# First tile of two out-projections begun inside the last attention pair, two weight blocks loaded there

## The edit

Heads 0 to 13 (those of the other pairs) of the out-projection's tile 0 are issued inside the attention block, into bank 5, at the slots that a table names: so many heads before the slot's weighted sum (in layer 0's slot 3 before `C` 1), so many at the slot's end. The last pair's small groups use banks 2 to 4 instead of 2 to 5. In the out-projection tile 0 has heads 14 and 15 left. Layer 1's tiles alternate between banks 5 and 4, its transposed norms use banks 6 and 7. Layer 0's first two 1 MB ternary weight blocks are loaded during the last pair.

```diff
+OUT_BANK, OUT_FROM = 5, (("C", 1), ("S", 2))
+HEADS_AHEAD = (
+    {(7, 3): (2, 0), (7, 4): (0, 1), (7, 5): (0, 1), (7, 6): (0, 1), (7, 7): (0, 2),
+     (8, 0): (0, 2), (8, 1): (0, 2), (8, 2): (1, 2)},
+    {(7, 1): (0, 1), (7, 2): (0, 1), (7, 3): (0, 1), (7, 4): (0, 1), (7, 5): (0, 1),
+     (7, 6): (0, 1), (7, 7): (0, 2), (8, 0): (0, 2), (8, 1): (0, 2), (8, 2): (1, 1)},
+)
+EARLY_HEADS = 2 * (PAIRS - 1)
...
+        def load_w12(sp, n):
+            sp.dma_start(wraw[:, n % 2, :], w["w12"][n]).then_inc(w12_loaded[n % 2], 16)
...
+        def project_head(t, h, bank):
+            for i, (a, c) in enumerate(((ctx_hi, u_hi), (ctx_hi, u_lo), (ctx_lo, u_hi))):
+                last = nc.tensor.matmul(ps[:, bank, :], a[:, h, t * P:(t + 1) * P], c[:, h, :],
+                                        start=(h == 0 and i == 0), stop=(h == H - 1 and i == 2))
+            return last
...
+            last_banks = {}
+            for it, slots in ((PAIRS - 1, range(4 if layer == 0 else 0, B)), (PAIRS, range(3))):
+                for s in slots:
+                    for g in TENSOR[layer][s]:
+                        if g[0] == "S" or g[0] == "K" and g[1] >= 2 and it < PAIRS:
+                            last_banks[it, g] = 2 + len(last_banks) % 3
...
+                        sp.wait_ge(split_lo, nth(PAIRS - 1, 2, 1))
+                        load_w12(sp, 0)
                         iteration(PAIRS - 1)
+                        sp.wait_ge(group_done, nth_group(PAIRS - 1, ("U", 0)))
+                        load_w12(sp, 1)
...
+                    def out_ahead(n):
+                        for h in itertools.islice(heads, n):
+                            if h == 0:
+                                wait_bank(pe, PAIRS - 1, OUT_FROM[layer], OUT_BANK)
+                                pe.wait_ge(sum_out, nth(PAIRS - 2, B, 1))
+                                pe.wait_ge(group_out, nth_group(PAIRS - 2, last_u))
+                            project_head(0, h, OUT_BANK)
...
                     def iteration(p, slots=range(B)):
                         for s in slots:
+                            ahead_n, behind_n = HEADS_AHEAD[layer].get(
+                                (p, s) if isinstance(p, int) else None, (0, 0))
                             for g in TENSOR[layer][s]:
+                                if g == (("C", 1) if (layer, s) == (0, 3) else ("S", s)):
+                                    out_ahead(ahead_n)
...
+                            out_ahead(behind_n)
...
-                for n in range(2 * WC):
-                    if n >= 2:
-
-                        sp.wait_ge(wused, n - 1)
-                    sp.dma_start(wraw[:, n % 2, :], w["w12"][n]).then_inc(wload[n % 2], 16)
+                for n in range(2, 2 * WC):
+                    sp.wait_ge(wused, n - 1)
+                    load_w12(sp, n)
...
-                    for h in range(H):
...
+                    for h in range(EARLY_HEADS if t == 0 else 0, H):
+                        last = project_head(t, h, OUT_BANK + t % 2)
                     last.then_inc(done, 1)
...
+                project(0)
                 pe.wait_ge(summed, 1)
                 nc.tensor.matmul(ps[:, 7, 0:2], ones[:, :], asum2, start=True,
                                  stop=True).then_inc(total, 1)
-                for t in range(6):
+                for t in range(1, 6):
                     project(t)
...
-                            tile(t, t % 2)
+                            tile(t)
                         if t >= 2:
-                            norm_turn(pe, m, t - 2, 4 + t % 2, m.high, banks=2)
+                            norm_turn(pe, m, t - 2, 6 + t % 2, m.high, banks=2)
```

More of the change, by code:

```diff
@@ L12 @@
+import itertools
 from contextlib import ExitStack
@@ L494, in flamingo @@
         abs_loaded = [sem(f"ternary_part_loaded{i}") for i in range(2)]
+        w12_loaded = [sem(f"o0_w_loaded{i}") for i in range(2)]
+        def load_w12(sp, n):
+            sp.dma_start(wraw[:, n % 2, :], w["w12"][n]).then_inc(w12_loaded[n % 2], 16)
         taken = sem("attention_taken")
@@ L598, in pair_of, with bank_at, sums_ps, wait_bank @@
                 return p if g in this or (g[0] == "K" and g[1] >= 2) else p + 1
+            def bank_at(p, g):
+                return last_banks.get((p, g), bank_of[g]) if isinstance(p, int) else bank_of[g]
             def bank(p, g):
[L601 to L609, removed]
+                return ps[:, bank_at(p, g), :]
+            def sums_ps(pair, s, slot):
+                it = pair if s + 3 == slot else pair + 1
+                return bank(it, ("S", slot))[:, 0:2 * S].rearrange("p (h n) -> p h n", h=2)
+            def wait_bank(eng, p, g, bank_no=None):
+                it, i = p, groups.index(g)
+                bank_no = bank_at(p, g) if bank_no is None else bank_no
                 while True:
-                    it = p if i >= 0 else p - 1
+                    i -= 1
+                    if i < 0:
+                        it, i = it - 1, len(groups) - 1
                     if isinstance(it, int) and it < -1:
                         return
-                    if runs(it, here[i]):
+                    if bank_at(it, groups[i]) == bank_no and runs(it, groups[i]):
                         break
-                    i -= 1
-                last = here[i]
+                last = groups[i]
                 if last[0] == "S":
@@ L871, in _ @@
                     gone = []
+                    heads = iter(range(EARLY_HEADS))
+                    def out_ahead(n):
[5 more added lines that the diff above has]
+                            project_head(0, h, OUT_BANK)
                     def iteration(p, slots=range(B)):
                         for s in slots:
+                            ahead_n, behind_n = HEADS_AHEAD[layer].get(
+                                (p, s) if isinstance(p, int) else None, (0, 0))
                             for g in TENSOR[layer][s]:
+                                if g == (("C", 1) if (layer, s) == (0, 3) else ("S", s)):
+                                    out_ahead(ahead_n)
                                 if first(p) and g in gone:
@@ L941, in sums_high @@
                         nc.scalar.activation(ctx_hi[:, ds(2 * p, 2), s * S:(s + 1) * S],
-                                             sums_ps(slot), ACT.Copy,
+                                             sums_ps(p, s, slot), ACT.Copy,
                                              scale=1.0 / (P_SCALE * KV_SCALE)).then_inc(sum_high, 1)
@@ L1067, in sums_low @@
                         nc.vector.scalar_tensor_tensor(
-                            ctx_lo[:, ds(2 * p, 2), s * S:(s + 1) * S], sums_ps(slot),
+                            ctx_lo[:, ds(2 * p, 2), s * S:(s + 1) * S], sums_ps(p, s, slot),
                             1.0 / (P_SCALE * KV_SCALE),
@@ L1349, in middle @@
             added = sem("o0_added")
-            wload = [sem(f"o0_w_loaded{i}") for i in range(2)]
             wused = sem("o0_w_used")
@@ L1496, in add @@
                     dve.wait_ge(done, t + 1)
-                    nc.vector.scalar_tensor_tensor(x_sb[:, t, :], ps[:, 5 + t % 2, :],
+                    nc.vector.scalar_tensor_tensor(x_sb[:, t, :], ps[:, OUT_BANK + t % 2, :],
                                                    gscaled[:, 0:1], x_sb[:, t, :],
@@ L1510, in ternary @@
                     g, c = n // WC, n % WC
-                    dve.wait_ge(wload[n % 2], 16 * (n // 2 + 1))
+                    dve.wait_ge(w12_loaded[n % 2], 16 * (n // 2 + 1))
                     if n >= 1:
@@ L1887, in _, with tile @@
                 def _(pe):
[L1888 to L1895, removed]
+                    def tile(t):
+                        for h in range(EARLY_HEADS if t == 0 else 0, H):
+                            last = project_head(t, h, OUT_BANK - t % 2)
                         last.then_inc(done, 1)
@@ L1917, in add @@
                         dve.wait_ge(done, t + 1)
-                        nc.vector.scalar_tensor_tensor(x_sb[:, t, :], ps[:, t % 2, :],
+                        nc.vector.scalar_tensor_tensor(x_sb[:, t, :], ps[:, OUT_BANK - t % 2, :],
                                                        gscaled[:, 1:2], x_sb[:, t, :],
@@ L1944, in _ @@
                     for t in range(NT):
-                        norm_high(act, m, t, 4 + t % 2)
+                        norm_high(act, m, t, 6 + t % 2)
         def ffn1():
```

## What the kernel has to compute

```python
# x: (8, 112, 512), ctx_512: (8, 375, 128); 16 heads, K = 128
def xattn(hidden_q, kv_c, Wq, w_kc_q, w_kc_kv, W_qr, W_kr, Wo):
    q_hk = (hidden_q @ Wq.T).reshape(B, S, H, K)
    q_big = jnp.einsum('bshk,hkq->bshq', q_hk, w_kc_q)      # layer 0: rope on q_big
    ...
    attn = jax.nn.softmax(jnp.einsum('bhsr,bhlr->bhsl', q_r, k_r), axis=-1)
    ctx_c = jnp.einsum('bhsl,bld->bhsd', attn, kv_r)
    ctx_lat = jnp.einsum('bhsd,hkd->bhsk', ctx_c, w_kc_kv)
    return ctx_lat.transpose(0, 2, 1, 3).reshape(B, S, H * K) @ Wo.T   # the out-projection

x = x + tanh(g_xattn[0]) * xattn0(layernorm(x), ctx_512, ...)
x = x + tanh(g_ffn[0]) * ternary_ffn(layernorm(x), w1, b1, w2, b2)   # quantised weights
x = x + tanh(g_xattn[1]) * xattn1(layernorm(x), ctx_512, ...)
x = x + tanh(g_ffn[1]) * ffn(layernorm(x), W0, bias0, W1, bias1)
```

## Baseline

| | |
|---|---|
| median of 3 runs | 1037.68 us (1036.01 to 1040.25) |
| the profiled execution: time, span | 1040.03 us, 1038.0 us |
| mean granted TensorE clock | 0.984 |
| TensorE busy | 957.6 us, 92% |
| VectorE busy | 664.6 us, 64% |
| ScalarE busy | 528.3 us, 51% |
| GpSimd busy | 519.8 us, 50% |
| layer 0's out-projection | first matmul at 431.4 us, last at 512.3 us |
| layer 1's out-projection | first matmul at 852.3 us, last at 927.8 us |

### One profiled run, no edit

The page is one execution under the profiler, slowest core; times in us unless marked ns, Lnnn a source line. Parts: engine busy times, 40 slices in busy tenths (PEclk is TensorE's granted clock), DMA queues, the critical chain, the costliest instruction groups (busy, mean ns, idle before and its releaser), DMA issues. The chain is left out here.

```text
span 1038.0 us, 19579 instructions
## 1 busy us (share of the span) xinstructions
PE 957.6 (92%) x6132; PEld 567.3 (55%) x6141; DVE 664.6 (64%) x1180; ACT 528.3 (51%) x1238; POOL 519.8 (50%) x652
## 2 busy tenths in 40 slices
PE   3679999999999999799989899999999979989998
PEld 1335555556565555444444567767777644444443
DVE  4788778787878777388677666676667643423012
ACT  2255666666666656400377267777677752116400
POOL 4477777676877777304224356666666641200000
PEclk9899999999999999999999899999999999999999
DMA  8213223131324211352020210222202014005001
GB/s 250 65 38 115 69 85 102 52 114 55 117 54 114 63 38 49 120 190 100 3 80 31 85 62 28 71 71 71 64 12 65 1 41 184 9 1 172 0 31 40
DMA packets 30344, 75.56 MB, mean 73 GB/s; under 512 B 4967, under 2 KB 11239, under 8 KB 28126
## 3 DMA queue, kind: packets, MB, share of 16 engines
q1 hardware_dynamic: 24706, 66.31, 20.4%
q10 hardware_dynamic: 5596, 8.70, 3.0%
HBM read 63.98 MB, written 3.68 MB: 65 GB/s over the span
## 5 line engine op out<-in xcount | busy, mean ns | idle before, releaser
L1222 POOL TENSOR_SCALAR scratch<-scratch,rinv 112x375 f32<-112x375 f32 x256 | 154.4, 616 | 139.3 <-DVE rinv L1062 139.3
L925 ACT ACTIVATE scratch<-ps,mxn 112x375 f32<-112x375 f32 x256 | 144.0, 570 | 36.5 <-DVE mxn L1057 35.0
L1057 DVE TENSOR_REDUCE mxn<-ps 112x2 f32<-112x750 f32 x128 | 119.6, 935 | 41.9 <-PE ps L718 41.4
L1203 POOL TENSOR_TENSOR scratch<-scratch 128x448 f32<-128x448 f32 x64 | 110.6, 1738 | 42.3 <-DVE scratch L1080 27.1
L772 PE MATMUL ps<-xnT,scratch 128*128 128x448 f16 x576 | 124.1, 363 | 6.5 <-DVE scratch L1136 3.6
L759 PE MATMUL ps<-scratch,kvn_hi 125*128 125x224 f16 x768 | 120.0, 261 | 5.3 <-DVE scratch L1102 2.3
L1214 POOL TENSOR_TENSOR scratch<-scratch 128x375 f16<-128x375 f32 x128 | 115.3, 901 | 10.9
L744 PEld LDWEIGHTS ps<-ident,scratch 112*125 112x125 f32 x768 | 100.9, 189 | 35.4 <-issue 26.7
L744 PE MATMUL ps<-ident,scratch 112*125 112x112 f32 x768 | 105.4, 273 | 9.3 <-DVE scratch L1125 9.2
L1125 DVE TENSOR_TENSOR scratch<-ps,scratch 125x672 f16<-125x672 f32 x128 | 108.7, 849 | 4.9 <-ACT scratch L935 4.9
L1080 DVE TENSOR_TENSOR scratch<-ps,ropeq 128x448 f32<-128x448 f32 x192 | 110.0, 615 | 2.1 <-PE ps L772 1.7
(11 more groups left out here) (168 smaller groups left out, 1479.1 us busy)
## 6 DMA issues: line engine op xcount, KB each, us to landing
scratch<-in_wq SPq DMA_DIRECT2D x16, 512.0 KB, 4.4
scratch<-in_wo SPq DMA_DIRECT2D x16, 512.0 KB, 3.6
wabs<-in_w ACTq DMA_DIRECT2D x32, 256.0 KB, 3.0
scratch<-in_w SPq DMA_DIRECT2D x8, 1024.0 KB, 4.9
scratch<-in_W SPq DMA_DIRECT2D x8, 1024.0 KB, 6.5
scratch<-scratch SPq DMA_DIRECT2D x64, 112.0 KB, 2.2
scratch<-in_kcq SPq DMA_DIRECT2D x8, 512.0 KB, 3.5
scratch<-in_qr SPq DMA_DIRECT2D x32, 128.0 KB, 3.0
```

What stands on the lines that cost most here:

```text
L925: last = nc.scalar.activation(prob[0:S, s % 2, hh, :], scores_ps[0:S, hh, 0:L], ACT.Exp, bias=mxn[0:S, s % 2, hh:hh + 1], accum_out=rsum[0 ...
L1057: nc.vector.tensor_reduce(mxn[0:S, s % 2, :], scores_ps[0:S, :, 0:L], AX_X, ALU.max, negate=True).then_inc(max_done, 1)
L1203: nc.gpsimd.tensor_tensor(roped[:, u % 2, rows], roped[:, u % 2, rows], turned[:, rows], ALU.add)\
L1222: last = nc.gpsimd.tensor_scalar(prob[0:S, s % 2, hh, :], prob[0:S, s % 2, hh, :], rinv[0:S, s % 2, hh:hh + 1], P_SCALE, ALU.mult, ALU.mult)
```

## Forecast, written ahead of the run

TensorE was taken to set the pace of both out-projections but to idle in the attention's last slots. Gains of 6.7 us (layer 1), 6.5 (layer 0) and 0.5 (clock) sum to 13.7 us, giving 1024 us, range 1018 to 1031.

## Timing with the edit

The kernel now needs 1.1% less time.

| | before | after |
|---|---|---|
| median | 1037.55 us (1036.01 to 1040.25, 4 runs) | 1024.46 us (1024.09 to 1027.76, 4 runs) |
| span of the profiled execution | 1038.0 us | 1022.8 us |
| mean granted TensorE clock | 0.984 | 0.987 |
| TensorE busy | 957.6 us | 953.1 us |

The ratio of after to before is 0.9892, 95% interval [0.9868, 0.9916]: faster by over 0.5%. The 1024.46 us lie beside the 1024 us that were forecast.

The account below looks back on a forecast made before the run.

Parts of the forecast that it names:

- the first term of the prediction: Both layers: 14 heads of 3 matmuls move from the out-projection into late attention slots, 42 x 0.2165 = 9.1 us per layer.
- 6.5 us for layer 0: Layer 0's late attention and projection: gain estimated as in layer 1, by TensorE's idle time, 6.5 us.
- 6.7 us for layer 1: Layer 1's late attention slots and projection: 9.1 us moved less 2.4 us of lengthened slots, 6.7 us gained.
- 0.5 us for the clock: Start of layer 0's projection, granted clock 0.79: fuller slots may keep it up in part, perhaps 0.5 us.
- the step that charged six slots with one head 0.21 us each: Layer 1's late slots: a 0.65 us head against 0.44 us idle lengthens each of six by 0.21, 1.3 us together.
- the step that let VectorE's chain start as much earlier as TensorE's: After layer 0's attention: the weight load behind VectorE's 10.9 us wait moves ahead too, so VectorE does not eat the 6.5 us.
- The rival that each head would lengthen its slot by its full 0.65 us: Attention slots: heads delay the engine loop, 18 us for 28 heads, cancelling the gain; 1042 us, slower by over 0.5% 0.04.
- the early megabyte loads hold up layer 0's small swap transfers: Layer 0's attention, part of the 1042 us rival: early loads delay swap transfers by some 4 us; slower chance 0.04.

## Looking back

### Why the prediction was right, and where it was not

The gain comes from 42 matmuls in each layer that ran on TensorE after the attention, where it sets the pace, and now run in the last slots of the attention, where it had been waiting for other engines. At 0.2165 us each they are worth 9.1 us a layer. That was the first term of the prediction, and it is the main cause: with the same matmuls issued in the slots but the first tile computed again in full after the attention, the kernel took 1037.87 us, no faster than the kernel before (1036.59 us beside it), while the change itself took 1024.46 us.

**The forecast of 1024 us was met at 1024.46 us, partly by luck: two terms were off in opposite directions.** By the medians the gain is 13.1 us, where 13.7 us were forecast. The profiled executions differ by 15.2 us, since the one before (1040.03 us) lies above its median of 1037.55 us: 5.3 us from layer 0 up to its second up-projection, 9.7 us from layer 1's attention and projection, and two small differences at other places that nearly cancel (below). The prediction had 6.5 us for layer 0, 6.7 us for layer 1, and 0.5 us for the clock.

**Layer 1 was put too low by the step that charged six slots with one head 0.21 us each.** A slot is one batch's share of an attention pair, and a head of the projection is three matmuls. The step subtracted the 0.44 us for which TensorE was idle in a slot from a head's 0.65 us. The six slots did not lengthen: together they took 20.15 us with the heads in them and 20.14 us before. Idle time in the trace begins at the end of the last matmul, but matmuls overlap: the keys' matmuls, the last ones before the idle time, stand at 0.65 us in the trace, and the head behind them began 0.48 us after their start (830.38 to 830.86 us). Read by starts, there was room: 1.09 us lay between the start of the keys' matmuls and the transposition before (836.68 to 837.77 us), which leaves 0.61 us, and the head took 0.64 (830.86 to 831.50). Only the slots with two heads and the last ones grew, by 0.8 us in all, where 2.4 us were charged for the whole layer. That is 1.6 of the 3.0 us that the forecast missed here. The rest is the clock. The projection itself became 10.5 us shorter, from 852.31 to 928.16 us before, from 846.81 to 912.16 us after; of this 9.1 us are the 42 matmuls, and 1.4 us are its first 11 matmuls, which took 3.96 us at a low clock before and about 2.55 us after, at 0.217 us from one to the next. That low clock is not there in every execution: with the weight loads moved but no head, the same matmuls ran at 0.217 us each from the start.

**Layer 0 was put too high by the step that let VectorE's chain start as much earlier as TensorE's.** The step was that VectorE, which turns weight blocks into ternary ones and adds the projected tiles to x, would lose no time against TensorE once its first weight load moved ahead too. Half of it was right, and it mattered. With 42 matmuls less, VectorE's chain binds, and with the weight loads put back behind the attention TensorE waited 7.77 us for it and the kernel took 1031.96 us instead of 1024.46. The first ternary block did begin 8.1 us earlier. But the addition behind it needs x, which is still loaded only after the attention: requested at 432.88 us, and VectorE went on at 441.82 us after waiting 2.69 us for it. The addition thus came 5.30 us earlier than before, and the write that TensorE waits for later on 4.75 us earlier. TensorE, which was further ahead, waited 1.71 us for it and then lost some 1.6 us with the clock at 0.88 and 0.91 in 484 to 500 us; 5.3 us were left. With the first tile of x in a transfer of its own, the wait went, in the profiled execution the dip too, and the kernel took 1020.58 us, 3.9 us less. There the way from the projection's first matmul to the second up-projection took 70.6 us, against 81.2 us before (431.54 to 512.75); less the 1.9 us by which layer 0's slots grew, that is a gain of 8.7 us. So without the wait for x the 6.5 us would have been too low, as in layer 1. The load that was moved uncovered the next load in line, which the prediction had not considered.

The early weight loads were worth nothing without the heads: 1037.33 us against 1036.59 us before, since VectorE then waited 7.54 us for tile 0. The heads alone saved 4.6 us, and in the profiled executions none of it in layer 0, whose second up-projection began 2.4 us later than before. Both together saved 13.1 us by the medians of their own runs. They are not two gains that add up; in layer 0 each takes away the wait behind which the other would be lost.

The rival that each head would lengthen its slot by its full 0.65 us, 18 us for 28 heads, is ruled out: layer 0's slots grew by 1.9 us and layer 1's by 0.8 us. Most of layer 0's 1.9 us lie at its two ends, by the times of VectorE's writes of weighted sums: 0.7 us come with the first two heads, in slot 3, and 0.9 us with the three heads before the last weighted sum. The rival also had the early megabyte loads hold up layer 0's small swap transfers. They did not do so enough to be seen; the first slots of that pair keep their distances within 0.1 us.

The clock was a small term on balance. In the two profiled executions it rose from 0.79 to 1.00 at the start of both projections. It was lower behind the new wait in layer 0, 0.88 where it had been 1.00, and in the first 8 us of the last feed-forward block, 0.65 where it had been 0.80; that block's first half became 0.85 us longer. In the kernel that issues the heads early and computes the first tile again in full, it was 1.00 at layer 0's start too and bought nothing on balance (1037.87 us). About 1.0 us of the span's difference lies at the end of layer 0's feed-forward, which the change does not touch: 16 transpositions took 1.89 us there before and 1.14 us after. What set the clock in that execution stays open.

### What to carry to other kernels

When an engine waits in one stage and sets the pace in the next, move a part of the next stage's work whose inputs are ready into the waits, and size the holes by the starts of instructions, since the idle time in a trace of overlapping matmuls understates them (0.44 us shown and 0.61 us there, in a slot of layer 1). Then list, for the engine that takes over the pace, every input that it needs first, not only the one that ended its wait before: here the weights were moved and x was not, and splitting x's load was worth another 3.9 us. Test parts of such a change together as well as alone, because a load that is worth nothing by itself (1037.33 us) was worth about 7 us once the matmuls had moved (1031.96 us without it, 1024.46 with it).

### What the runs showed of the hardware

TensorE's clock fell to its lower level after stretches in which the engine was only partly busy (4.58 of 8 us in layer 0 of the kernel before, then a granted clock of 0.79), and not in every execution at the same place. Layer 1's projection began with 11 matmuls in 3.96 us in the kernel before, and at 0.217 us each in the kernel with the weight loads moved but no heads, with the same 1.14 us of idle time before it. In layer 0's projection in the kernel before, the first weight loads stand 0.43 us apart, twice the 0.2165 us of the later matmuls. Those are the levels of 1.2 and 2.4 GHz. TensorE's weight loads there:

```profile
432.36 0.15 PEld L1648 LDWEIGHTS ps<-arena 128*128 128x128 f16 x1 [0.28 <-issue]
432.79 0.15 PEld L1648 LDWEIGHTS ps<-arena 128*128 128x128 f16 x1 [0.28 <-issue]
```

The Trainium skill's page "TensorE: Matmul & The Clock Gate", section "Wait — 56ns, not 53.3ns?", gives 426.7 and 215.7 ns from start to start for 512 columns at the two levels; the trace agrees, with 0.43 us and, for the run of 230 matmuls in 49.80 us, (49.80 - 0.38) / 229 = 0.216 us.

VectorE's ternary operations are not of one length: the same pair took 1.29 and 2.35 us in most places and 2.10 and 3.24 us at 469 to 475 us in the kernel after, just when GpSimd, which had waited for the fourth projected tile, did three additions at 467.51 to 475.76 us. Those took 2.75 us each, and the next one, with less beside it, 1.27 us. No run isolates that.
